# Layer 2's routed experts on rows sorted by expert, in 15 slots of 256 rows

**Profile.** One profiled execution on the slowest core, in us unless ns is written; L12 is line 12 of the kernel. 1 busy time (PEld: TensorE's weight loads), 2 busy tenths in 40 slices (PEclk: granted clock), 3 DMA queues, 4 the chain that ended last, 5 costly groups with the idle time before them and its releaser, 6 DMA issues. The chain is left out here.

```text
span 1817.4 us, 27427 instructions
## 1 busy us (share of the span) xinstructions
PE 1530.0 (84%) x9332; PEld 1198.5 (66%) x9332; DVE 1030.9 (57%) x2283; ACT 770.6 (42%) x1782; POOL 182.1 (10%) x566
## 2 busy tenths in 40 slices
PE   5577779989876857767799999999969999999967
PEld 3454457763545724445578888888857888878756
DVE  5678655557575658898456666666653333323334
ACT  3677533325313336676244333433334333333323
POOL 0000000000253000000000000000003333333110
PEclk9899889979796876797699999999988999999998
DMA  7211021100000012110221111111020000000000
GB/s 237 83 56 51 20 84 48 59 1 1 1 1 1 0 49 80 46 46 35 87 73 63 56 56 55 55 55 55 1 116 1 1 1 1 0 0 1 1 1 24
DMA packets 32453, 72.61 MB, mean 40 GB/s; under 512 B 3555, under 2 KB 14179, under 8 KB 30581
## 3 DMA queue, kind: packets, MB, share of 16 engines
q1 hardware_dynamic: 32372, 71.57, 11.2%
HBM read 64.15 MB, written 7.41 MB: 39 GB/s over the span
## 5 line engine op out<-in xcount | busy, mean ns | idle before, releaser
L723 PE MATMUL bank<-layer_experts_x_parts,yer_experts_weight_parts 128*128 128x512 f32 (+1 forms) x1584 | 388.7, 395 | 2.4 <-ACT layer_experts_work L774 2.4
L723 PEld LDWEIGHTS bank<-layer_experts_x_parts,yer_experts_weight_parts 128*128 128x128 f32 (+1 forms) x1584 | 278.9, 182 | 72.2 <-ACT layer_experts_work L774 3.0
L736 PEld LDWEIGHTS bank<-yer_experts_weight_parts,yer_experts_hidden_parts 128*128 128x128 f32 (+1 forms) x1584 | 205.7, 190 | 21.8 <-DVE yer_experts_hidden_parts L850 6.9
L736 PE MATMUL bank<-yer_experts_weight_parts,yer_experts_hidden_parts 128*128 128x256 f32 (+1 forms) x1584 | 212.3, 283 | 5.6 <-DVE yer_experts_hidden_parts L850 5.6
L357 PE MATMUL bank<-ident,layer_attention_work 128*128 128x128 f32 x640 | 147.0, 336 | 82.4 <-DVE layer_attention_work L476 52.9
L838 DVE TENSOR_TENSOR layer_experts_work<-bank,layer_experts_work 128x512 f32<-128x512 f32 (+1 forms) x132 | 91.1, 690 | 184.2 <-ACT layer_experts_work L782 184.2
L357 PEld LDWEIGHTS bank<-ident,layer_attention_work 128*128 128x128 f32 x640 | 81.5, 162 | 147.6 <-ACT layer_attention_work L420 71.6
L782 ACT ACTIVATE layer_experts_work<-bank 128x512 f32<-128x512 f32 (+1 forms) x132 | 78.7, 596 | 185.5 <-PE bank L723 185.5
L430 ACT ACTIVATE layer_attention_work<-bank 128x128 f16<-128x128 f32 (+3 forms) x256 | 112.0, 437 | 94.4 <-PE bank L367 93.5
L790 ACT ACTIVATE yer_experts_hidden_parts<-layer_experts_work 128x512 fp32r<-128x512 f32 (+1 forms) x132 | 83.5, 633 | 155.1 <-DVE layer_experts_work L843 155.1
L470 DVE TENSOR_REDUCE layer_attention_work<-bank 128x1 f32<-128x128 f32 (+3 forms) x256 | 125.0, 488 | 41.4 <-PE bank L350 36.2
(11 more groups left out here) (289 smaller groups left out, 2246.1 us busy)
## 6 DMA issues: line engine op xcount, KB each, us to landing
layer_experts_ring<-in_l_gu SPq DMA_DIRECT2D x10, 1280.0 KB, 5.8
layer_attention_big<-qk_parts SPq DMA_DIRECT2D x128, 96.0 KB
layer_experts_combine_b<-combine_weights SPq DMA_DIRECT2D x18, 512.0 KB, 3.8
layer_experts_ring<-in_l_down SPq DMA_DIRECT2D x10, 640.0 KB, 7.1
qk_parts<-layer_attention_big SPq DMA_DIRECT2D x8, 768.0 KB, 6.3
layer_attention_big<-qk_parts SPq DMA_DIRECT2D x64, 64.0 KB
layer_experts_ring<-in_l_gu SPq DMA_DIRECT2D x8, 352.0 KB, 4.2
layer_attention_wq<-in_l_wq SPq DMA_DIRECT2D x1, 2048.0 KB, 9.8
```

The source lines that it names most:

```text
L723: last = pe.matmul(c.bank[2 * (k % 2) + m][0:rows, :], split_weights(ch, 0, a)[:, kk, m, :], x_parts[:, b, kk, half * 512:(half + 1) * 512 ...
L736: last = pe.matmul(Y[t // 2][:, (t % 2) * D:(t % 2 + 1) * D], hidden_parts[0:rows, a, k % 2, q * P:(q + 1) * P], split_weights(k // 2, 1, ...
```

**Old kernel.**

| what | value |
|---|---|
| median of 3 runs | 1814.58 us (1812.71 to 1815.88) |
| profiled execution, its span | 1817.4 us |
| TensorE matmul busy | 1530.0 us (84%) |
| VectorE busy | 1030.9 us (57%) |
| ScalarE busy | 770.6 us (42%) |
| GpSimd busy | 182.1 us (10%) |
| page, GB/s of the first slice (the busiest of the 40) | 237 |
| page, GB/s of the slices of layer 2's experts | 55 to 73 |

**Reference program.**

```python
# T = 1024 tokens, H = 256 features, I = 640 inner, E = 8 routed, 2 chosen, 2 shared
scores = sigmoid(einsum('th,eh->te', xt, w_router))
topk_w, topk_i = top_k(scores, 2)
topk_w = topk_w / sum(topk_w, axis=-1, keepdims=True)
comb = zeros((T, E)).at[arange(T)[:, None], topk_i].add(topk_w)
gate = silu(einsum('th,eih->tei', xt, wg))
up = einsum('th,eih->tei', xt, wu)
expert_out = einsum('tei,ehi->teh', gate * up, wd)
out = einsum('te,teh->th', comb, expert_out)
sgate = silu(einsum('th,jih->tji', xt, sg))
sup = einsum('th,jih->tji', xt, su)
out = out + einsum('tji,jhi->th', sgate * sup, sd)
```

**Modification.** Layer 2's feed-forward gets a function of its own. The router's top two are ranked within their experts by a matmul with a triangle of ones; each token gets two row numbers in a buffer of 15 x 256 rows, where every expert starts at a multiple of 256. GpSimd scatters the normalised rows into that buffer in DRAM (16 indirect transfers of 128 rows), and gathers the results at the end (16 more). Between the two shared experts, which run on all tokens as before, 15 slots are computed, each with the weights of the expert that a register read from a table names. A slot is five units of 256 rows. The combine weights are applied to the gathered rows. The buffer is zeroed by a transfer issued at the start of layer 2's attention.

```diff
 def layer2_experts(nc, c):
-    mixture(nc, c, "l2f", L2_EXPERTS, c.l2_router, c.l2_router_loaded, c.dram["l2_gu"],
-            c.dram["l2_down"], c.combine_dram[0:10], SigmoidRouting())
+    HALVES = 2
+    SH = HALVES * NCH
+    NU = SH + SLOTS * NCH + SH
+    C0 = SH + SLOTS * NCH
...
+    def width(k):
+        return 512 if is_shared(k) else SLOT
...
+    def chunks_at(k):
+        return [ch for ch in range(SPARE, NW) if max(0, first_use(ch) - 2) == k
+                and (ch >= NCH or ch - 2 == k)]
+    def high_weights(act, ch):
+        i, n = divmod(ch, NCH)
+        if n == 0:
+            act.wait_ge(wts_loaded[i % 2], 32 * (i // 2 + 1))
+        if ch >= NCH:
+            act.wait_ge(s["down_done"], last_use(ch - NCH) + 1)
+        for half in range(2):
+            act.activation(split_weights(ch, half, 0), raw_weights(ch, half), ACT.Copy)\
+                .then_inc(s["wts_high"], 1)
+    def low_weights(dve, ch):
+        for half in range(2):
+            dve.wait_ge(s["wts_high"], 2 * ch + half + 1)
+            dve.tensor_tensor(split_weights(ch, half, 1), raw_weights(ch, half),
+                              as_f32(split_weights(ch, half, 0)), ALU.subtract)\
+                .then_inc(s["wts_split"], 1)
+    def turned_at(k):
+        if k == SH - 1:
+            return 0
+        if SH <= k < C0 and (k - SH) % NCH == 2 and (k - SH) // NCH + 1 < SLOTS:
+            return (k - SH) // NCH + 1
+        return None
...
+        def _(sp):
+            load_expert(0, gu_dram[E], down_dram[E])
+            sp.wait_ge(s["table_ready"], 1)
+            for slot in range(SLOTS):
+                e = sp.value_load(expert_of[0:1, slot:slot + 1], min_val=0, max_val=E - 1)
+                if slot >= 1:
+                    sp.wait_ge(s["wts_split"], 2 * NCH * slot)
+                load_expert(slot + 1, gu_dram[bass.ds(e, 1), :, :].rearrange("o p n -> (o p) n"),
+                            down_dram[bass.ds(e, 1), :, :].rearrange("o k n -> (o k) n"))
+                if slot == 0:
+                    sp.wait_ge(s["scattered"], 16 * 2 * NT)
+                if slot >= 2:
+                    sp.wait_ge(s["xs_turned"], slot - 1)
+                sp.dma_start(xs[:, slot % 2, :, :],
+                             xs_dram[slot * SLOT:(slot + 1) * SLOT, :].rearrange("(q p) d -> p q d", p=P))\
+                    .then_inc(xs_loaded[slot % 2], 16)
+                if slot >= 3:
+                    store_rows(slot - 3)
...
+        def _(pool):
+            pool.wait_ge(c.xs_zeroed, 16)
+            pool.wait_ge(f.norm_ready, NT)
+            for a in range(2):
+                pool.wait_ge(s["rows_ready"], a + 1)
+                for t in range(NT):
+                    pool.indirect_dma_start(
+                        out=xs_dram, out_offset=bass.IndirectOffsetOnAxis(ap=rows[:, a, t:t + 1], axis=0),
+                        in_=c.xn[:, t, :], in_offset=None, bounds_check=ROUTED_ROWS - 1,
+                        oob_is_err=False).then_inc(s["scattered"], 16)
+            for i in range(2):
+                pool.wait_ge(y_stored[i], 16 * ((SLOTS + 1 - i) // 2))
+            for t in range(NT):
+                for a in range(2):
+                    pool.indirect_dma_start(
+                        out=back[a][:, t, :], out_offset=None, in_=ys_dram,
+                        in_offset=bass.IndirectOffsetOnAxis(ap=rows[:, a, t:t + 1], axis=0),
+                        bounds_check=ROUTED_ROWS - 1, oob_is_err=False).then_inc(gathered[t // 2], 16)
...
+        def _(pe):
+            for k in range(NU + 2):
+                if k < NU:
+                    gate_up(k)
+                if k == 1:
+                    counts()
+                if turned_at(k) is not None:
+                    turn(turned_at(k))
+                if k >= 2:
+                    if k - 2 == NCH:
+                        pe.wait_ge(s["rows_ready"], 2)
+                    down(k - 2)
...
+        def _(act):
+            for k in range(NU + 3):
+                if 1 <= k <= NU:
+                    high_hidden(k - 1)
+                if k < NU:
+                    act.wait_ge(s["gate_up_done"], k + 1)
+                    if k >= 2:
+                        act.wait_ge(s["hidden_ready"], k - 1)
+                    act.activation(silu[:, k % 2, 0:width(k)], gate_bank(k), ACT.Silu)\
+                        .then_inc(s["silu_done"], 1)
+                    for ch in chunks_at(k):
+                        high_weights(act, ch)
...
+        def _(dve):
+            route_scores()
+            for k in range(NU + 1):
+                if 1 <= k <= NU:
+                    low_hidden(k - 1)
+                if k < NU:
+                    hidden_of(k)
+                    for ch in chunks_at(k):
+                        low_weights(dve, ch)
+                if k == 1:
+                    route_rows()
+                    route_table()
...
+            dve.wait_ge(s["weights_ready"], 1)
+            for t in range(NT):
+                if t % 2 == 0:
+                    dve.wait_ge(gathered[t // 2], 64)
+                add_rows(t, 0, 6)
+            for t in range(NT):
+                add_rows(t, 1, 6 + t + 1)
+            dve.wait_ge(s["x_added"], 6 + 2 * NT)
+            add_shared(NU - 1, Y_LAST[1], 1)
...
+def clear_rows(sp, c):
+    zeros = c.zerob.bitcast(F32)[:, 0:D].unsqueeze(1).to_broadcast([P, ROUTED_ROWS // P, D])
+    sp.dma_start(c.xs_dram.rearrange("(a p) d -> p a d", p=P), zeros).then_inc(c.xs_zeroed, 16)
```

More of the change, by code:

```diff
@@ L1767, in layer2_attention @@
               lambda t: [(lvT[:, t * P:(t + 1) * P], c.l2_vup[0:LATENT, :])],
-              c.l2_wout, 1.0 / LATENT ** 0.5, Before(), None, True, lambda sp: None)
+              c.l2_wout, 1.0 / LATENT ** 0.5, Before(), None, True, lambda sp: clear_rows(sp, c))
 L3H, L3D, L3KV = 16, 128, 4
@@ L2236, in declare @@
     c.l2_router = sb("l2_router", [P, DC, 8])
+    c.xs_zeroed = c.sem("xs_zeroed")
     c.l1_small_loaded, c.l1_in_loaded = c.sem("l1_small_loaded"), c.sem("l1_in_loaded")
@@ L2360, in program @@
         c.dram, c.out = dram, out
-        c.combine_dram = nc.dram_tensor("combine_weights", (L2_EXPERTS.total, TOK), F32).ap()
+        c.combine_dram = nc.dram_tensor("combine_weights", (L0_EXPERTS.total, TOK), F32).ap()
+        c.xs_dram = nc.dram_tensor("rows_in", (ROUTED_ROWS, D), F32).ap()
+        c.ys_dram = nc.dram_tensor("rows_out", (ROUTED_ROWS, D), F32).ap()
         c.sem = lambda name: ctx.enter_context(nc.semaphore(name))
```

356 lines of the change are left out of this document (added).

**Effect.** Run time went down by 8.6%.

The kernel takes 1660.8 us (median of 4 runs, 1658.8 to 1661.8) against 1815.2 us for the kernel before: the ratio is 0.914, with a 95% interval of 0.9113 to 0.9166. That is 154 us less; the prediction was 1678 us, 137 us less, in a range of 1645 to 1728.

What follows compares the result with a forecast made beforehand. TensorE was taken to bound layer 2's experts: -421 (old units) + 84 (shared) + 180 (routed) = -157 us. Ends at 20 us, less the combine round trip's gain, left about -137: 1678 us, range 1645 to 1728.

Steps and rivals of the forecast that it cites:

- TensorE bounds the stage: Layer 2's experts: TensorE sets the time, all 100 old units, 421 us, lying on the path.
- The 4.21 us a unit: Old kernel's expert units between 930 and 1330 us: 95 units in 400 us, 4.21 us each.
- a routed unit needs 18 x 0.12 = 2.16 us of TensorE: Routed slots: each 256-row unit has 18 matmuls of 256 columns at 0.12 us, 2.16 us.
- with hand-overs 2.4 us: Routed slots: 2.4 us a unit including hand-overs between engines, 180 us for 75 units.
- three engines come out level: Routed units: TensorE, VectorE and ScalarE each need 2.1 to 2.3 us a unit.
- 1.94 us for four steps: VectorE in a routed unit: 3 x 0.42 + 0.69 = 1.94 us, before row splits.
- 0.1 was forecast: Routed slots: a slot's four transposes add about 0.1 us to a unit.
- the two ends cost 20 us: Both ends of the stage: sixteen scatters and gathers under 42 us of shared units each, then sixteen row additions, cost 20 us.
- what the combine round trip gave: Ends of the stage: an unsized saving from the combine weights' round trip, set against the 20 us.
- The rival: Routed slots: TensorE pauses, clock halves, matmuls take 0.25 us, 75 units 336 us, kernel about 1834 us; slower 0.04.

**Why the prediction was right, and where its sum was off.**

The kernel became 154 us faster where 137 had been forecast. The main cause is that TensorE streams fewer expert rows: 2 x 1024 + 15 x 256 = 5888 instead of 10 x 1024 = 10240, at nearly the same price (a 256-column matmul 0.12 us, as before; a 512-column one, which the old units used for gate and up, 0.23 us). The stage, from the first normalised row of layer 2's experts to that of layer 3's attention, fell from 445.8 to 283.0 us. In it TensorE's units at their own pace (their number times the distance between two of them where nothing is waited for) fell from 418.0 to 256.7 us, 161 us of the stage's 163. That is 38.6% for 42.5% fewer rows, since a row in a slot costs 45 ns where it cost 41. With 31 slots, 9984 rows, and everything else of the change kept, the kernel took 1842.8 us, above the 1812.4 of the kernel before.

1. Forecast: TensorE bounds the stage, and all of its units lie on the path. Right. With the combine weights left out of the old kernel VectorE lost 63 us of work in 400 us, and the units kept their 4.18 us. In the new kernel, with the gate and up splits and most of their loads taken away, the 15 slots took 169.8 us in place of 173.8, while dropping 4 of a unit's 18 matmuls brought them to 152.8 us. The 4.21 us a unit that the prediction took for the old kernel were a little high: it divided 400 us by the units in a window whose last 4 us hold no gate matmul any more (the last one starts at 1325.9). The units came every 4.18 us.

2. Forecast: a routed unit needs 18 x 0.12 = 2.16 us of TensorE. Right to the hundredth: the trace shows 2.16. The Trainium skill, "TensorE: Matmul & The Clock Gate", section "LDWEIGHTS (loading the stationary operand)", gives about columns / 1.2 ns for a load of weights; by that, an estimate, the 128 columns here take 107 ns. No run here shows this price by itself: the records of the loads in the slots last 192 ns in the mean and overlap, and the 120 ns are the distance from one matmul with its load to the next. No run shows a narrower slot either.

3. Forecast: with hand-overs 2.4 us, since three engines come out level. Too high. The mean with the transposes was 11.54 / 5 = 2.31 us, so 15 slots took 173 us and not 180. The step that was off is that the engines come level. VectorE's cost was added up from durations, 1.94 us for four steps. With four matmuls fewer in a unit the trace shows these four back to back every 1.68 us, since each begins before the last has ended. In the kernel after, VectorE had 25 of 150 us free and TensorE 2.5, so there was little to add for hand-overs. The transposes cost somewhat more than reckoned, 0.74 us a slot or 0.15 a unit, where 0.1 was forecast.

4. Forecast: the two ends cost 20 us, less what the combine round trip gave. This is the term that was mis-sized: the parts of the stage outside the units' own pace went from 27.8 to 26.3 us. The start took 3.7 us less, of which 2.4 are the clock and not the change: the same instructions took 9.8 us in three profiles, with a granted clock of 0.67 over the first 10 us, and 12.2 us in two others, with 0.50. The waits between the units fell by 3.1 us: the combine round trip was worth about 5 (the old kernel without it), and new waits for the slots' rows took part of that back. Only the end cost something, 5.3 us more, where VectorE adds 16 gathered blocks of rows in 6.4 us. The scatters and gathers, 21 us each, were hidden by the shared experts, 42 us on either side. That the scatters were hidden and not merely cheap was shown by starting them 17 us later: the stage grew by 15.7 us. For the gathers only the trace tells it: the last one landed at 1157.6 us, and VectorE came to the rows at 1162.3. The Trainium skill, "DMA: Bandwidth & Descriptors", section "Anatomy of one DMA — SWDGE (gpsimd) path", fits 2.0 us + bytes / 436e3 to a transfer of this path, by which 128 KB would take 2.3 us, an estimate. The trace comes near it with medians of 2.6 us to landing for a scatter and 2.8 for a gather, 0.3 and 0.5 us more; one scatter took 6.8. GpSimd's 1.3 us between two of them comes out of the trace alone.

5. The rival: if TensorE pauses in each unit, its clock may fall to half and the gain be lost. This did not happen: the granted clock was 1.00 throughout the slots, and TensorE was busy for 147.5 of 150 us. One long pause does have that effect, as the run with the scatters 17 us later showed, with a clock of 0.53 just behind a wait of 15.9 us.

The sum with measured terms is -418.0 + 83.6 + 173.1 - 1.5 = -162.8 us for the stage. The rest of the execution was 5.1 us longer in the two profiles, 4.7 of it in layer 3's attention, and the medians differ by 154. So the forecast missed the stage by 26 us, and some 8 of these were given back outside it, which it hadn't reckoned with. Layer 3's attention, the same program in all seven profiles, is longer where the granted clock in its first 60 us is lower: 434.2 us at 0.85 (the kernel before), 438.8 to 438.9 at 0.82 (three profiles, the kernel after among them), 439.4 and 439.6 at 0.75, 442.3 at 0.73. What lowers the clock there is open. The old kernel without combine weights had 0.75, and its pause ahead of layer 3 is as short as before (7 us); the longer pause that the change brings (12.3 us) therefore isn't shown to be the reason.

**What to carry to other kernels.**

Where one engine is busy from end to end and its instructions have a constant price, count what it must stream: sorted slots pay even when 15 x 256 rows are provided for 2048 that are used. Put the latency of scatter and gather beside work that doesn't need them, and count the cover: here 42 us held the routing and 21 us of scatters with 2 us to spare. Read an engine's price from the distance between starts in a dense stretch, not from the sum of durations.

**What the runs showed of the hardware that was not expected.**

VectorE's consecutive steps overlap at their edges: two splits whose mean durations are 0.692 and 0.418 us took 1.03 us together, and a unit's four steps (1.94 us by durations) repeated every 1.68 us.

An indirect transfer of 128 rows of 1 KB occupies GpSimd for 1.0 us and can be issued every 1.3 us, and its rows land 2.6 us (scatter) or 2.8 us (gather) after issue in the median, once 6.8. Sixteen of them beside TensorE at full clock left its units at 4.18 us.

The same instructions ran at different granted clocks from one profile to the next: the first 10 us of the new function at 0.67 or 0.50, which moved its first gate matmul by 2.4 us.
